# Attention scores with k's set-apart copies as weights, exponentials over two banks, and maxima a head group ahead, in a layer of attention and routed experts on 8 cores

## The chip, the cores and the metric

The program runs on the 8 NeuronCores of one Trainium2 chip. Each core handles 2 of the 16 sequences and nothing passes between the cores. The metric is the device time of the slowest core in microseconds: 198.06 us is the median of 3 runs of the kernel before (196.32 to 198.45).

## The reference

For x of 16 sequences x 512 positions x 128 features:

```
xn  = layernorm(x)
out = x + attention(xn) + experts(xn)
attention: q, k, v = xn Wq' + bq, xn Wk' + bk, xn Wv' + bv      (16 heads of 8 features)
           scores = q k' / sqrt(8) + slope[head] * (key - query), minus infinity for key > query
           y = softmax(scores) v;   y Wo' + bo
experts:   gates = sigmoid(xn Wg'); 32 experts in 4 groups, the 2 best groups, their 8 best experts,
           weights normalised and times 2.5; each expert silu(xn G') * (xn U') D', inner width 64;
           plus one shared expert of inner width 128
```

All data are float32.

## The kernel before

**Tiling.** A core has B = 2 sequences (batches) of S = 512 positions, TILES = 4 tiles of 128. Experts are taken in pairs: with the shared expert UNITS = 17 units a batch, 34 in all. The 16 heads are taken in groups of PER = 4, so NG = 8 head groups on a core, group n being heads of batch n // 4. Each engine has its instructions in one order written out by hand; engines meet through semaphores alone.

**The steps.** `schedule` makes one step k for each of the 34 units. In a step PE projects the unit's gate and up parts in three passes each (`project_unit`, `three_passes`, L938 to L941: high times high, low times high, high times low in the rounded type fp32r), and does the down projection (`down`, L1006, plain fp32) of units whose hidden part has been weighed. ScalarE takes the gate's silu (`gate`, L471), DVE multiplies it by the up part (`hide`, L741), POOL multiplies by the routing weight (`weigh`, L384), whose rows SP fetches in chunks of 2 units through a ring of 4 (`spread_weights`, L308). Other work hangs on given steps through constants: the routing of a batch on DVE (`ROUTING_AT`, L665 to L735, begun for batch 1 at step 12 after `logits` on PE and `gate_tanh` on ScalarE), the projections of k and q (`QK_AT`), of values (`VALUES_AT`), the copies set apart (`K_APART_AT`, `Q_APART_AT`), and the maxima of group 0 (`MAXIMA_AT`).

**k and q.** ScalarE adds the bias (L511) and rounds (L513), POOL takes the difference as the low part (`split_qk`, L389), and SP copies the 32 rows of a head group three times into `kq_rows` (`fill_rows`, L318: high, low, high of k against high, high, low of q), three transfers a group. Rows 96 to 127 hold fixed rows from memory (loaded once by POOL, L395): the ALiBi terms, room for the maxima, and steps that keep scores above the diagonal low. `kq_rows` has room for 4 groups; batch 1's rows are fetched in the attention stage.

**Set apart.** A matmul over 128 rows would mix the 4 heads of a group. So a copy of k with all rows but those of head j set to zero is made for each j (`k_apart`), and the same of q (`q_apart`), each copy a 128x512 multiplication by a column of a constant. DVE, POOL and ScalarE share them (L763, L410, L570, L493). They lie over the expert weights that are no longer needed.

**Maxima.** For the softmax a bound per query and head is taken: `maxima(n, r)`, r = 0 to 4, each two 128x512 matmuls (10 blocks, weights q_rows, moving k_apart) and one more for each block on the diagonal (L1024, 4 in all) into two banks; DVE reduces the two banks in one instruction (`maximum`, L784 and L786); DVE merges and splits them in high and low (`split_maxima`); PE transposes (`turn_maxima`); ScalarE writes them into q_rows (`move_maxima`, L485, four casts).

**Scores.** `scores(n, p)` makes one 128x512 block: keys of tile kb as weights (k_rows), queries of tile qb of the four heads as moving side (q_apart), 10 blocks a group, in two PSUM banks in turn. `exponentials(n, p)` takes the exponential of one bank (L562) into `weights`, which lies over the hidden units. POOL clears the triangle of the block on the diagonal (`clear_diagonal`, L434, 4 a group; in the last group PE adds a mask instead, L1058). `multiply(n, kb)` makes products with the values (L1083, plain fp32, 32 columns of weights a head), then ScalarE moves the sums (L577), PE transposes them, DVE divides (L812, L815).

**Order in a group.** In iteration n of the loop PE does scores(n, 0 to 9), maxima(n+1, 2 to 4), turn_maxima(n+1), maxima(n+2, 0 and 1), and the products, the last one (kb = 3) after the next group's second score. The q copies of n+1 come after move_maxima(n+1), and scores(n+1, 0) waits for all four. The last group has banks of its own for half the products, so that the end runs in two halves (`half_*`).

## Time and profile before

| | |
|---|---|
| median of 3 runs | 198.06 us (196.32 to 198.45) |
| the profiled execution: its own time | 196.72 us |
| its span (slowest core), range over the cores | 195.0 us (192.7 to 195.0) |
| PE busy | 176.7 us (91%), 872 matmuls |
| DVE busy | 128.7 us (66%) |
| ScalarE busy | 103.5 us (53%) |
| POOL busy | 111.6 us (57%) |
| chain that ended last, by engine | PE 63%, DVE 19%, ACT 7%, issue 4%, DMA 3% |
| read from memory | 13.35 MB |

The span runs from the first to the last instruction of one execution; the run's time has 1.7 us around it. Busy time is a sum over stages that differ: routing and units up to 45 us, units and down projections to 105, then the head groups. The chain of waits tells, from the end back, what each step waited for.

### The profile page before, as it was taken

How to read it: one execution, taken by the hardware profiler on the slowest of the kernel's cores; microseconds unless marked ns; L12 is line 12 of the kernel's file. 1: busy time of each engine (PE TensorE's matmuls, PEld its weight loads, DVE VectorE, ACT ScalarE, POOL GpSimd, SP SyncE). 2: the span in 40 equal slices, each digit the busy share in tenths (PEclk: the TensorE clock that was granted, in tenths of full speed). 3: DMA queues.
4: the chain of work that ended last, by engine and by line, in shares of the span. 5: the costliest groups of instructions: out<-in, count | busy, mean ns of one | idle time of the engine just before them, and what ended most of it. 6: DMA issues, size and time to landing. Idle time of an engine off the chain costs nothing.

```text
span 195.0 us, 2726 instructions; the slowest of 8 cores (192.7 to 195.0 us)
## 1 busy us (share of the span) xinstructions
PE 176.7 (91%) x872; PEld 107.8 (55%) x872; DVE 128.7 (66%) x263; ACT 103.5 (53%) x203; POOL 111.6 (57%) x117
## 2 busy tenths in 40 slices
PE   5795878997999979999999999999998999998993
PEld 2274545864775646666666554646464557462442
DVE  1439999998533385354585299798888887885202
ACT  2385434563123241312355358787877876877860
POOL 3649411028942999972556717869695949534200
PEclk9998799999999999999999999999999999999999
DMA  4899500079989257992000003031301201000001
GB/s 116 213 300 219 169 2 0 30 208 235 235 201 241 69 174 197 211 219 62 0 0 3 0 0 73 10 63 21 74 6 37 49 0 54 5 0 0 0 3 54
DMA packets 11750, 17.32 MB, mean 89 GB/s; under 512 B 1976, under 2 KB 5432, under 8 KB 11576
## 3 DMA queue, kind: packets, MB, share of 16 engines
q1 hardware_dynamic: 11688, 16.63, 34.5%
q0 software_dynamic: 48, 0.52, 1.2%
q8 instruction: 7, 0.11, 0.2%
q14 instruction: 7, 0.06, 0.1%
HBM read 13.35 MB, written 0.66 MB: 72 GB/s over the span
## 4 chain that ended last, share of the span: by engine, by line
PE 63%; DVE 19%; ACT 7%; issue 4%; DMA 3%; SPq 2%; DVEq 0%; ACTq 0%
PE sums_ps L1006 14%; PE score_pair L1056 10%; DVE gate_up L763 7%; PE sums_ps L1083 6%; PE quad L1035 5%; PE quad L939 5%; PE quad L941 5%; PE quad L940 5%; ACT kq_rows L485 3%; DMA raw<-in_wu 3%; PE quad L1024 3%; PE misc_ps L935 2%; ACT hidden L562 2%; DVE hidden L741 2%; PE score_pair L1035 1%
## 5 line engine op out<-in xcount | busy, mean ns | idle before, releaser
L562 ACT ACTIVATE hidden<-score_pair 128x512 f32<-128x512 f32 x76 | 43.7, 597 | 18.8 <-PE score_pair L1056 16.6
L384 POOL TENSOR_TENSOR hidden<-hidden,raw 128x512 f32<-128x512 f32 x32 | 40.9, 1304 | 13.1 <-DVE hidden L741 10.6
L471 ACT ACTIVATE hidden<-quad 128x512 f32<-128x512 f32 x34 | 20.4, 600 | 50.5 <-PE quad L941 50.4
L741 DVE TENSOR_TENSOR hidden<-quad,hidden 128x512 f32<-128x512 f32 x34 | 23.3, 689 | 27.2 <-PE quad L941 23.9
L939 PE MATMUL quad<-xt_hi,gate_up 128*128 128x512 f32 x66 | 34.4, 521 | 6.0 <-DVE hidden L741 6.0
L786 DVE TENSOR_REDUCE parts<-quad 128x4 f32<-128x1024 f32 x28 | 33.9, 1222 | 8.0 <-PE quad L1035 7.7
L410 POOL TENSOR_TENSOR gate_up<-kq_rows,const 128x512 fp32r<-128x512 f32 x31 | 33.5, 1097 | 3.2 <-ACT kq_rows L485 3.2
L1056 PE MATMUL score_pair<-gate_up,kq_rows 120*128 120x512 f32 (+1 forms) x76 | 31.9, 452 | 3.0 <-DVE gate_up L763 2.7
L1006 PE MATMUL sums_ps<-hidden,wd 128*128 128x512 f32 x68 | 32.8, 592 | 0.0
L434 POOL TENSOR_SCALAR_AFFINE_SELECT hidden<-hidden 128x512 f32<-128x512 f32 x28 | 17.8, 634 | 21.7 <-ACT hidden L562 21.7
L941 PE MATMUL quad<-xt_lo,gate_up 128*128 128x512 f32 x66 | 26.6, 403 | 0.0
L940 PE MATMUL quad<-xt_hi,gate_up 128*128 128x512 f32 x66 | 26.5, 402 | 0.0
L1035 PE MATMUL quad<-gate_up,kq_rows 120*128 120x512 f32 x70 | 23.9, 409 | 0.1
L1056 PEld LDWEIGHTS score_pair<-gate_up,kq_rows 120*128 120x128 f32 (+1 forms) x76 | 13.9, 190 | 16.4 <-ACT hidden L562 6.8
L1083 PE MATMUL sums_ps<-hidden,values 128*32 128x256 f32 (+3 forms) x240 | 21.4, 437 | 0.4 <-ACT hidden L562 0.4
L763 DVE TENSOR_SCALAR gate_up<-kq_rows,const 128x512 fp32r<-128x512 f32 x22 | 19.5, 927 | 2.9 <-ACT kq_rows L485 2.5
L939 PEld LDWEIGHTS quad<-xt_hi,gate_up 128*128 128x128 f32 x66 | 12.7, 193 | 15.5 <-DVE hidden L741 9.3
L1006 PEld LDWEIGHTS sums_ps<-hidden,wd 128*128 128x128 f32 x68 | 12.6, 189 | 7.5 <-issue 4.9
L940 PEld LDWEIGHTS quad<-xt_hi,gate_up 128*128 128x128 f32 x66 | 12.8, 194 | 5.8 <-issue 4.1
L1035 PEld LDWEIGHTS quad<-gate_up,kq_rows 120*128 120x128 f32 x70 | 13.2, 190 | 3.3 <-issue 1.0
L374 POOL TENSOR_TENSOR gate_up<-raw,gate_up 128x512 fp32r<-128x512 f32 (+2 forms) x10 | 10.9, 1114 | 6.4 <-ACT gate_up L450 6.4
L941 PEld LDWEIGHTS quad<-xt_lo,gate_up 128*128 128x128 f32 x66 | 12.7, 192 | 3.0
(138 smaller groups left out, 200.7 us busy)
## 6 DMA issues: line engine op xcount, KB each, us to landing
raw<-wt_rows SPq DMA_DIRECT2D x32, 256.0 KB, 5.0
kq_rows<-kq_split SPq DMA_DIRECT2D x24, 128.0 KB, 3.1
wd<-in_wd SPq DMA_DIRECT2D x1, 1088.0 KB, 12.9
raw<-in_wg SPq DMA_DIRECT2D x3, 256.0 KB, 6.7
raw<-in_wu SPq DMA_DIRECT2D x3, 256.0 KB, 7.9
x_rows<-in_x SPq DMA_DIRECT2D x2, 256.0 KB, 4.8
kq_rows<-in_fixed POOLq DMA_DIRECT2D x1, 512.0 KB, 10.8
out<-result SPq DMA_DIRECT2D x1, 256.0 KB, 2.3
```

The source lines that it names most:

```text
L384: pool.tensor_tensor(slot, slot, spread[:, c % SPREAD_RING, r % CHUNK, :], ALU.mult).then_inc(weighted, 1)
L410: pool.tensor_tensor(out[n % 2][:, j, :], rows[n % GROUPS].bitcast(F32), mask, ALU.mult).then_inc(done, 1)
L562: act.activation(weights[:, kb, :, qb * P:(qb + 1) * P], bank("score", n, p).rearrange("p (j q) -> p j q", j=PER), ACT.Exp).then_inc(score ...
L763: V.tensor_scalar(out[n % 2][:, j, :], rows[n % GROUPS].bitcast(F32), const[:, own + j:own + j + 1], None, ALU.mult).then_inc(done, 1)
L786: V.tensor_reduce(out[:, (4, 5, 3, None, 2)[r], :], ps.rearrange("p i (j k) -> p j i k", j=PER), AX.XY, ALU.max, negate=True).then_inc(don ...
L939: pe.matmul(out, lhs[0], rhs[0], start=True, stop=False)
L940: pe.matmul(out, lhs[1], rhs[0], start=False, stop=False)
L941: return pe.matmul(out, lhs[0], rhs[1], start=False, stop=True)
L1006: pe.matmul(ffn_ps[:, :], wd[:, tile(u)], hidden[:, k % HIDDEN_RING, :], start=u == 0, stop=u == UNITS - 1).then_inc(summed, 1)
L1035: last = pe.matmul(out.rearrange("p (j k) -> p j k", j=PER), q_rows[g][0:ROWS, tile(qb)], k_apart[n % 2][0:ROWS, :, tile(kb)], start=True, ...
L1056: last = pe.matmul(out.rearrange("p (j q) -> p j q", j=PER), k_rows[n % GROUPS][rows, tile(kb)], q_apart[n % 2][rows, :, tile(qb)], start= ...
L1083: last = pe.matmul(out[32 * j:32 * j + 32, (first - start) * P:(end - start) * P], values[:, b, at:at + 32], weights[:, kb, j, first * P:e ...
```

## The change

**Scores.** k_apart takes the weights' side and q_rows, whole, the moving side: there is no q_apart any more. `scores(n, i)`, i = 0 to 5, is (kb, h): key tile kb (0, 1, 2) and heads 2h and 2h + 1, one bank for each head. For kb = 0 it is 512 columns a head, for kb = 1 it is 384 and behind them the 128 columns of key tile 3, for kb = 2 it is 256. `exponentials(n, i)` takes both banks in one instruction (1,024, 1,024 or 512 columns) into `weights[n % 2]`, of which there are two now, laid out by SEGMENT.

**Pairs in turn.** Three pairs of banks serve scores and maxima alternately; a use waits for the one before it on its pair. In the steps k, q, values and the maxima of groups 0 and 1 all use the third pair (list `BESIDE`).

**Maxima.** All of group 1's stand in the steps (29 to 33); iteration n of the loop does maxima(n+2, 0 to 4) between its scores. DVE merges them; POOL splits them (DVE for group 0). POOL makes all k copies from group 2 on, one group further ahead, in four places.

**k and q.** The scale goes into Wq beforehand. ScalarE adds the bias and rounds in one instruction; DVE makes the low part in one (`split_kq`); POOL has no part in it. They stand in steps 10 and 12 (batch 0), 18 and 20 (batch 1) on all three engines. `kq_rows` has room for all 8 groups, the fixed rows are loaded twice, and SP fetches a batch's twelve transfers in a row at steps 13 and 21. POOL's weighing waits for at least 15 hidden units.

**Masks.** The fixed steps are two to a tile, at 44 and 88 positions; POOL clears the diagonal in the last group too, and the clearing of kb = 1 and 3 waits for the fourth exponential.

```diff
-SCORES = [(kb, qb) for kb in range(TILES) for qb in range(kb, TILES)]
+SEGMENT = [0, 512, 1024, 896]
+COLUMNS = 1280
+MULTIPLY = [0, 1, 3, 2]
+SCORES = [(0, 0), (0, 1), (1, 0), (1, 1), (2, 0), (2, 1)]
...
-        kq_rows = held("kq_rows", [P, GROUPS, 2, S], F32R)
+        kq_rows = held("kq_rows", [P, NG, 2, S], F32R)
...
-        k_apart = [gate_up[:, :, n * S:(n + 1) * S] for n in range(2)]
-        q_apart = [gate_up[:, :, n * S:(n + 1) * S] for n in range(2, 4)]
+        k_apart = [gate_up[:, :, n * S:(n + 1) * S] for n in range(4)]
...
+        pairs = [quad[:, 0:2, :], quad[:, 2:4, :], score_pair[:, :, :]]
...
-        SPLIT_ATTENTION_AT, QK_AT, VALUES_AT, ROWS_AT = 10, ((12, 13), (19, 21)), (17, 18), (12, 13, 15, 18)
-        K_APART_AT, MAXIMA_AT, MAX_TURN_AT, Q_APART_AT = ((21, 22, 22, 22), (25, 29, 33, 31)), (23, 24, 25, 27, 28), 30, (31, 31, 30, 31)
+        SPLIT_ATTENTION_AT = 8
+        BESIDE = [(10, ("kq", 0, 0)), (12, ("kq", 0, 1)), (16, ("values", 0)), (18, ("kq", 1, 0)), (20, ("kq", 1, 1)), (21, ("values", 1))]
+        BESIDE += [(k, ("max", 0, i)) for i, k in enumerate((23, 24, 25, 26, 27))]
+        BESIDE += [(k, ("max", 1, i)) for i, k in enumerate((29, 30, 31, 32, 33))]
+        TURN_AT = 29
+        ROWS_AT = (13, 21)
+        K_APART_AT = (20, 21, 21, 22)
...
+        slots = []
+        for n in range(NG - 1):
+            for i in range(NS):
+                slots.append(("score", n, i))
+                if n + 2 < NG and i < NM:
+                    slots.append(("max", n + 2, i))
+        USES += [(i % 3, use) for i, use in enumerate(slots)]
+        USES += [((2, 1)[i % 2], ("score", NG - 1, i)) for i in range(NS)]
...
-                pool.wait_ge(hidden_full, k + 1)
+                pool.wait_ge(hidden_full, max(k + 1, LAG))
...
+            set_apart(2, range(PER))
+            split_maxima(1)
+            for n in range(NG):
+                set_apart(n + 3, (0,))
                 clear_diagonal(n, 0)
-                k_set_apart(n + 2, [1, 2])
+                set_apart(n + 3, (1,))
                 clear_diagonal(n, 1)
+                clear_diagonal(n, 3)
+                set_apart(n + 3, (2,))
+                set_apart(n + 3, (3,))
                 clear_diagonal(n, 2)
-                q_set_apart(n + 1)
-                clear_diagonal(n, 3)
+                if n + 2 < NG:
+                    split_maxima(n + 2)
...
+                act.activation(kq_split[:, HI_OF[w], :].bitcast(F32R), pair("kq", b, w)[:, 0, :], ACT.Identity, bias=(bk, bq)[w][:, 0:1]).then_inc(kq_rounded, 1)
...
+                act.activation(weights[n % 2][:, 2 * h:2 * h + 2, SEGMENT[kb]:SEGMENT[kb] + width], pair("score", n, i)[:, :, 0:width], ACT.Exp).then_inc(act_free, 1)
...
+                V.scalar_tensor_tensor(lo, pair("kq", b, w)[:, 0, :], (bk, bq)[w][:, 0:1], hi, ALU.add, ALU.subtract).then_inc(dve_free, 1)
...
+            def scores(n, i):
+                kb, h = SCORES[i]
+                out = take_pair("score", n, i)
+                if i == 0:
+                    pe.wait_ge(misc_free, MISC_FREE["max", n])
+                blocks = [(kb, 0)] + ([(3, 3 * P)] if kb == 1 else [])
+                for block, (t, at) in enumerate(blocks):
+                    for j in range(2):
+                        last = pe.matmul(out[:, j, at:at + S - t * P], k_apart[n % 4][:, 2 * h + j, tile(t)], q_rows[n][:, t * P:], start=block == 0, stop=(t, at) == blocks[-1])
+                last.then_inc(pair_full, 1)
```

PE's loop after (down projections of the last units stand whole before it):

```
for n in 0..6:  scores 0, maxima(n+2, 0), scores 1, multiply(n-1, 2), maxima(n+2, 1), turn_maxima(n+1),
                scores 2, maxima(n+2, 2), scores 3, turn_sums(n-1) (ffn of batch 1 for n = 0),
                multiply(n, 0), maxima(n+2, 3), scores 4, multiply(n, 1), maxima(n+2, 4), scores 5,
                (heads of batch 0), multiply(n, 3), (output projection of batch 0)
group 7:        scores 0, multiply(6, 2), scores 1, scores 2, turn_sums(6), scores 3, multiply(7, 0),
                scores 4, multiply(7, 1), scores 5, half_turn_sums(0), multiply(7, 3), multiply(7, 2), ...
```

ScalarE in a group: exponentials 0 and 1, move_sums(n-1), move_maxima(n+1), exponentials 2 to 5. DVE: maximum(n+2, 0 to 2), divide(n-1), maximum(n+2, 3 and 4), merge_maxima(n+2).

## Rows read from the trace of the kernel before

**Rows 1.** Busy us by stretch: PE, loads, DVE, ACT, POOL; clock, DMA, GB/s.
```profile
80.00:105.00 25.00, 25.00 (x92) 16.48 (x90) 14.11 (x20) 9.23 (x18) 14.59 (x12) 1.00 0.33 81
130.16:140.12 9.96, 9.52 (x61) 5.39 (x62) 8.45 (x13) 7.76 (x16) 7.79 (x9) 1.00 0.19 40
```

**Rows 2.** Chain of waits, attention stage: start us, us, what.
```profile
111.62 0.47 PE quad L1035 x2
...
120.23 0.50 PE score_pair L1056
...
121.20 0.23 PE score_pair L1056
...
121.79 0.43 PE score_pair L1056
...
171.15 0.50 PE score_pair L1056
...
181.09 0.50 PE score_pair L1056
...
189.24 0.38 ACT sums_t L584
```

**Rows 3.** Order of time, PE: start us, us, what [idle before].
```profile
130.16 0.50 PE L1056 MATMUL score_pair<-gate_up,kq_rows 128*128 128x512 f32 x1 [0.44 <-DVE gate_up L763]
```

**Rows 4.** Chain of waits, output projection of batch 0.
```profile
160.35 1.09 PE misc_ps L1101 x8
```

**Rows 5.** Groups by shape, 105 to 195 us: total us, mean ns.
```profile
L562 ACT ACTIVATE hidden<-score_pair 128x512 f32<-128x512 f32 x76 | 43.7, 597 | 18.8 <-PE score_pair L1056 16.6 <-PE score_pair L1024 1.2
L786 DVE TENSOR_REDUCE parts<-quad 128x4 f32<-128x1024 f32 x28 | 33.9, 1222 | 8.0 <-PE quad L1035 7.7 <-PE quad L1024 0.3
L410 POOL TENSOR_TENSOR gate_up<-kq_rows,const 128x512 fp32r<-128x512 f32 x31 | 33.5, 1097 | 3.2 <-ACT kq_rows L485 3.2
...
L434 POOL TENSOR_SCALAR_AFFINE_SELECT hidden<-hidden 128x512 f32<-128x512 f32 x28 | 17.8, 634 | 21.7 <-ACT hidden L562 21.7
...
L485 ACT CAST kq_rows<-misc_ps 8x128 fp32r<-8x128 f32 x28 | 7.2, 256 | 0.4
...
L584 ACT COPY sums_t<-sums_ps 128x256 f32<-128x256 f32 x1 | 0.4, 373 | 0.0
```

**Rows 6.** Order of time, DVE and POOL, routing of batch 1.
```profile
38.80 0.23 DVE L668 TENSOR_SCALAR th<-th 128x128 f32<-128x128 f32 x1 [0.21 <-ACT th L460]
...
41.98 1.23 DVE L701 TENSOR_TENSOR net<-net 128x16 f32<-128x16 f32 x1
43.24 0.17 DVE L702 TENSOR_TENSOR net<-net 128x16 f32<-128x16 f32 x1
...
41.87 1.30 POOL L389 TENSOR_TENSOR kq_split<-passing,kq_split 128x512 fp32r<-128x512 f32 x1 [7.65 <-ACT kq_split L513]
...
45.88 1.27 POOL L384 TENSOR_TENSOR hidden<-hidden,raw 128x512 f32<-128x512 f32 x1
```

**Rows 7.** Order of time, PE, prologue; one stretch of the busy table.
```profile
18.23 0.79 PE L939 MATMUL quad<-xt_hi,gate_up 128*128 128x512 f32 x1 [2.10 <-DVE hidden L741]
18.82 0.63 PE L940 MATMUL quad<-xt_hi,gate_up 128*128 128x512 f32 x1
...
44.99 0.50 PE L939 MATMUL quad<-xt_hi,gate_up 128*128 128x512 f32 x1 [1.56 <-DVE hidden L741]
...
18.00:20.00 2.00, 1.77 (x4) 1.48 (x5) 1.99 (x4) 0.00 (x0) 1.84 (x2) 0.56 0.94 305
```

**Rows 8.** Order of time, PE, first maxima.
```profile
73.43 0.47 PE L1035 MATMUL score_pair<-gate_up,kq_rows 120*128 120x512 f32 x1 [1.37 <-DVE gate_up L763]
```

**Rows 9.** Order of time, ScalarE, first exponential.
```profile
105.54 1.28 ACT L562 ACT_TABLE_LOAD   x1 [0.62 <-PE score_pair L1056]
```

**Rows 10.** SP's transfers; landing times of the weight rows.
```profile
45.98 5.79 SPq L318 DMA_DIRECT2D kq_rows<-kq_split  x9
...
DMA to landing us min/median/max: 3.6/5.0/8.0
```

More of the change, by code:

```diff
@@ L56 @@
 ROWS = R_ALIBI + 4 * PER
-STEP = P // (P - ROWS)
 NG = B * GROUPS
@@ L393, in _ @@
             split_w(0)
-            pool.dma_start(kq_rows[R_MAX:, :, :, :], dram["fixed"]).then_inc(fixed_in, 16)
+            for b in range(B):
+                pool.dma_start(kq_rows[R_MAX:, b * GROUPS:(b + 1) * GROUPS, :, :], dram["fixed"]).then_inc(fixed_in, 16)
             for c in range(1, len(W_CHUNKS)):
@@ L524, in _ @@
                 gate(k)
-                for b in range(B):
-                    for w in range(2):
-                        if k == QK_AT[b][w] + 1:
-                            round_qk(2 * b + w)
+                for at, use in BESIDE:
+                    if k == at and use[0] == "kq":
+                        round_kq(*use[1:])
                 if k == XT1:
@@ L609, in _ @@
             move_sums(n - 1)
-            for p in range(2, 9):
-                exponentials(n, p)
+            for i in range(2, NS):
+                exponentials(n, i)
             half_moves(0)
-            exponentials(n, 9)
             half_moves(1)
@@ L758, in move_values @@
                 bias = bv[:, :].rearrange("p (h d) -> p h d", d=DH).unsqueeze(1).to_broadcast([P, TILES, HEADS, DH])
-                V.tensor_tensor(out, bank("values", b).rearrange("p (t h d) -> p t h d", t=TILES, d=DH), bias, ALU.add).then_inc(score_free, 1)
-            def set_apart(n, js, rows, own, out, done):
-                for j in js:
-                    V.tensor_scalar(out[n % 2][:, j, :], rows[n % GROUPS].bitcast(F32), const[:, own + j:own + j + 1], None, ALU.mult).then_inc(done, 1)
@@ L765, in q_set_apart @@
[L765 to L781 removed]
+                V.tensor_tensor(out, pair("values", b)[:, 0, :].rearrange("p (t h d) -> p t h d", t=TILES, d=DH), bias, ALU.add).then_inc(dve_free, 1)
@@ L858, in _ @@
                     break
-                if k - 1 in MAXIMA_AT:
-                    maximum(0, MAXIMA_AT.index(k - 1))
-                if k - 1 == MAXIMA_AT[-1]:
-                    split_maxima(0)
                 hide(k)
+                for at, use in BESIDE:
+                    if k == at and use[0] == "kq":
+                        split_kq(*use[1:])
+                    if k == at and use[0] == "values":
+                        move_values(*use[1:])
+                    if k == at and use[0] == "max":
+                        maximum(*use[1:])
+                        if use[2] == NM - 1:
+                            merge_maxima(use[1])
+                            if use[1] == 0:
+                                split_maxima(0)
+                for j in range(PER):
+                    if k == K_APART_AT[j]:
+                        set_apart(0, j)
                 for at, piece, b in beside:
@@ L1014, in project_values @@
             def project_values(b):
[L1015 to L1017 removed]
+                out = take_pair("values", b)
                 for i in range(TILES):
[L1019 to L1024 removed]
+                    last = pe.matmul(out[:, 0, tile(i)], xt_raw[:, b, tile(i)], wv[:, :], start=True, stop=True)
@@ L1082, in multiply @@
                         at = (kb * HEADS + g * PER + j) * (DH + 1)
-                        last = pe.matmul(out[32 * j:32 * j + 32, (first - start) * P:(end - start) * P], values[:, b, at:at + 32], weights[:, kb, j, first * P:end * P],
-                                         start=kb == 0, stop=kb == end - 1)
+                        column = SEGMENT[kb] - kb * P
+                        last = pe.matmul(out[32 * j:32 * j + 32, (first - start) * P:(end - start) * P], values[:, b, at:at + 32], weights[n % 2][:, j, column + first * P:column + end * P],
+                                         start=kb == 0, stop=kb == (2 if end == TILES else end - 1))
                 last.then_inc(multiplied, 1)
@@ L1127, in _ @@
             for _ in range(WARM):
-                pe.matmul(score_ps[0], values[:, 0, 0:P], values[:, 0, 0:S], start=True, stop=True)
+                pe.matmul(score_pair[:, 0, :], values[:, 0, 0:P], values[:, 0, 0:S], start=True, stop=True)
             pe.wait_ge(const_in, 16)
```

466 lines of the change are left out of this document (185 added, 281 removed).

## The prediction

> **What bounds the kernel now.** I read the busy table by stretch first: from 80 to 105 us the matmul engine is busy throughout, at the full clock, and in a steady head group it is busy 9.52 of 9.96 us while DVE (8.45), ScalarE (7.76) and POOL (7.79) have slack [rows 1]. The chain of waits gives the landmarks: the group loop begins at 111.62, group 1's first score at 120.23, group 6's at 171.15, group 7's at 181.09, the last move of sums at 189.24 [rows 2]. Last, the matmul stream: at the end of each group it stands 0.44 us until DVE has set q apart [rows 3]. With the pipeline's lead of some 0.25 (a matmul in a stream starts 0.23 after the last and shows 0.40), a group holds about 9.96 - 0.44 - 0.25 = 9.25 us of PE work. So the change's removal of the q copies frees at most 0.7 us a group; the rest must come from elsewhere.
>
> **Steady groups (1 to 5).** Removed: four copies of q a group. New chain: maxima come a whole group ahead, so nothing in a group waits for its own. PE keeps 14 matmuls of maxima; the ten 512-column score matmuls (0.23 each [rows 2], 2.33) become four of 512, four of 384, four of 256 and four of 128, the same 5,120 columns in 16 pieces. No fp32r matmul under 512 columns is in this trace. Bounds: by columns alone +0; at the full 0.23 for each piece 16 x 0.233 - 2.33 = +1.4. The nearest row is the output projection, 128 columns with a weight load each: 1.09 / 8 = 0.136 [rows 4]. I take 0.136 for the eight short ones and 0.18 for the 384s: 0.93 + 0.71 + 1.09 = 2.73, +0.40. Group: 9.25 + 0.40 = 9.65.
> By the Trainium skill (TensorE: Matmul & The Clock Gate, Back-to-back issue gap) a stream of load and matmul with 128 columns runs at about 81 ns a pair; the trace's 136 ns differs, and by the page the forecast would be about 2 us lower.
> Is PE still last? ScalarE: 512 columns take 0.597, 256 take 0.373 [rows 5], so an extra 256 costs 0.225 and 1,024 about 1.05 (bounds: 1.0, and 1.2 for two separate ones). Four of 1.05, three of 0.60 (one is the move of sums) and four casts of 0.26 are 7.0. DVE: five reductions of 1.22, and 0.7 for dividing and merging, are 6.8. POOL: four k copies at 1.10, four clearings at 0.63 and two small splits are about 7.5. With three pairs a use waits for the one three back; walking a group with these durations, the tightest place is the fourth score pair, 0.1 us late behind DVE's second reduction. PE sets it. Before, groups 1 to 5 took 171.15 - 120.23 = 50.92, five times 9.95 and 1.2 for the output projection between; after, 5 x 9.65 + 1.2 = 49.45. **-1.5.**
>
> **Prologue.** POOL's split of k and q becomes one DVE instruction, placed inline. At step 12 ScalarE rounds q before it does the second batch's tanh, and DVE splits q before the routing. The walk, from the logits to the routing's first instruction (38.80 [rows 6]; the logits ended 0.34 before it): the logits end 1.18 later, since k's projection (three matmuls and a switch, 0.78) and the attention weights' split on DVE (0.40, moved from step 10 to 8 and so ahead of the batch's normalisation) now stand before them; q's projection 0.76; ScalarE with bias 0.7; DVE's split 0.6. In all 1.18 + 0.76 + 0.73 + 0.60 - 0.34 = +2.93. POOL's weighing now waits for the fifteenth hidden unit, 48.7 instead of 45.88 [rows 6]; PE asks for the first weighed units near 52.7, so that costs nothing while PE itself comes no earlier. Against the +2.93, the routing's L701 took 1.23 beside POOL's 1.30 us split, where its neighbour L702 takes 0.17 [rows 6]; that split is gone, -1.06. PE stands for this routing at 44.99 already [rows 7], so nothing hides it: **+1.9.**
> The Trainium skill (SBUF — State Buffer, Who interferes with whom) says that a DVE instruction with two SBUF inputs contends with a GpSimd instruction that reads SBUF; the trace agrees, 1.23 against 0.17. By that rule the new small merges of maxima, beside POOL's k copies, may each take about 1.2; they are a group ahead and off the path.
> PE's idle there grows from 1.56 to some 3.1. After an idle of 1.56 the clock held; after one of 2.10, at 18.23, matmuls took 0.63 instead of the usual 0.40 and the granted clock of 18 to 20 us was 0.56 on average, that is mostly 1.2 of 2.4 GHz [rows 7]. Nearest to 3.1 is the 2.10: some three us at half speed, in which PE does eight matmuls or so at twice 0.23 (+1.8), part of it under the wait for the next hide. Bounds 0 and +2; I take **+1.0.**
>
> **First k copies.** DVE made three of them in one step, and PE stood 1.37 (with the lead, 1.5) before the first maxima [rows 8]. They are spread over steps 20 to 22: **-1.5.** The queue behind them on DVE (k=21: hide 0.69, values 0.69, two copies of 1.2) is 3.8 in a 4.1 us step, so no hide is late.
>
> **Work moved across the loop's start.** All of group 1's maxima now stand among the FFN steps: 14 x 0.233 = +3.3; leaving before the loop: four scores 0.9 and five matmuls of maxima 1.2. **+1.2.** PE is full there, so every matmul counts.
>
> **Iteration 0.** ScalarE used to load the exponential's table (1.28 [rows 9]) under the last down projections. Now the first score comes after them. From its start: full at 0.7, table to 2.0, exponential to 3.1; PE has filled the other two pairs by 1.5 and stands until 3.1. ScalarE goes on: second exponential 4.0, ffn sums 4.6, maxima of group 1 5.65, then exponentials to 6.7, 7.6, 8.4. PE: maxima 3.1 to 3.8, third score pair 3.9 to 4.6, maxima to 5.1, fourth to 5.9, ffn transposes (they share a bank with the maxima moved at 5.65) 6.3, first product 7.3, four matmuls of maxima 8.3, fifth score pair 8.6, product 9.3, maxima 10.1, sixth 10.4, last product 10.8. It was 120.23 - 111.62 = 8.6: **+2.2.** POOL, after its last weighing, makes four copies for group 2 (4.2); they end 6.4 after the last unit, just as PE has done six down projections and one score pair and asks for them: nothing, with no cover left.
>
> **Group 6** has no maxima left; ScalarE sets it. First exponential at 0.76, two of them, the sums, the maxima of 7, and two more end at 6.2; then the clearing on POOL (0.64), products with k block 1 at 6.9, and behind these in PE's order the last score pair at 7.65. Next group's start at 8.4, where it was 9.94: **-1.5.**
>
> **Group 7.** PE no longer adds the masks; POOL clears. Score pair 1 stands in PE's order behind group 6's last product, which waits for the last exponential and its clearing (1.1 in). Two pairs alternate, so each score waits for the exponential two back. The walk: exponentials end 1.8, 3.4, 4.8, 6.25, 7.2; clearing 6.9; products 7.0 to 7.75; last score full 8.3; exponential 8.9; clearing 9.6; after the half turn, products to 10.6. The move of the second half's sums starts at 10.6 instead of 189.24 - 181.09 = 8.15: **+2.5.** What follows it is unchanged.
>
> **DMA.** The fixed rows are fetched twice (0.5 MB more, one POOL issue), landing before anything needs them. SP now issues batch 1's twelve row transfers at step 21 in a row: 5.79 / 9 = 0.64 each [rows 10], 7.7 us in which no weight rows are sent. The ninth chunk then lands near 85, its unit is weighed by 86.3, and PE wants it at about 86: 0, with its cover used up.
>
> **Sum.** -1.5 + 1.9 + 1.0 - 1.5 + 1.2 + 2.2 - 1.5 + 2.5 = +4.3. The profiled execution took 196.72 (span 195.0 and 1.7 around); 201.0 after. The median of the runs is 198.06, 0.7% above that execution; on its scale 202.4.
>
> **Rivals.** (1) **Faster.** The first matmul after a product takes 0.43 of the chain (121.79) where one in the stream takes 0.23 (121.20) [rows 2]. If that is the handshake for a single bank and not the product's own end, the new order, with three pairs in turn and one wait for two banks, drops it along with the like delay ahead of each product: five places of 0.3 in each of five groups, -7.5: 194.9. For it: those rows. Against: before 130.16 the bank had long been free, and the matmul shows 0.50 all the same [rows 3]. It decides if a group comes under 9.0. 16%. (2) **About the same.** Short matmuls cost their columns alone (-2.0) and the clock holds in the prologue (-1.0): 199.4. 20%. (3) **Slower still.** Short fp32r matmuls cost as much as long ones: +1.0 a group for five groups: 207.4; half of that if only the 128-column ones do. Nothing in the trace excludes it. 15%. (4) The row transfers at step 21 hold up the weight rows: landing takes 3.6 to 8.0 us [rows 10]; at the slow end PE stands about 3: 205.4. 8%. Forecast 41%.
>
> **Numbers.** A measurement tells about 1% from no change: under 196.1 is faster, over 200.0 slower. From the cases: faster 0.16, the first; same 0.23, the second and the near edge of the forecast's own spread; slower 0.61, the rest. The range, 196.5 to 206.5, reaches from the top of the first case to the near half of the third.
>
> **What would show it.** Groups 1 to 5 at 9.6 to 9.7 apart; L701's like at 0.17 and the up projection of unit 15 near 46.9; an exponential of two banks at 1.05; PE idle for the table at iteration 0; a last group of 10.6. A steady period under 9.2, or a last group under 9, would make the forecast wrong.

## The result and the profile after

The changed kernel takes **208.5 us** (median of 4 runs, 207.07 to 209.42), the kernel before on the same chip 197.19 (4 runs, 196.32 to 198.45). The ratio is 1.056, 95% interval 1.046 to 1.066. The forecast was 202.4 with a range to 206.5: right about the sign, too low by 6. The profiled execution of after took 209.42 with a span of 207.7 on its slowest core, core 7; before, 196.72 and 195.0. So 12.7 us of span are to be found. In some executions, whatever the kernel, one die's cores, or both dies', run their matmuls at a lower granted clock and the time is some per cent longer: whole times and ratios below leave these out, and periods are read on a core at the full clock.

The page of after, parts 1 and 2 (busy us, share, instructions; then tenths of full clock in 40 slices of the span):

```profile
PE 184.1 (89%) x916; PEld 116.5 (56%) x916; DVE 119.2 (57%) x235; ACT 93.8 (45%) x161; POOL 103.0 (50%) x125
...
PEclk9998899995999999999999999999999999999975
```

The clock dips three times. The dip around 20 us is that of [rows 7]; the one in slice 10 (47 to 52 us) and the one at the very end are new. The stretches, busy us of PE, loads, DVE, ACT and POOL, then the granted clock; core 7:

```profile
46.00:54.00 8.00, 7.00 (x21) 5.61 (x22) 5.05 (x20) 0.60 (x1) 5.10 (x5) 0.57 1.03 236
142.70:153.30 10.60, 10.37 (x70) 6.04 (x69) 6.96 (x9) 6.75 (x12) 6.92 (x10) 1.00 0.00 0
...
200.00:207.70 7.70, 4.41 (x22) 2.68 (x14) 1.31 (x5) 1.12 (x3) 0.00 (x0) 0.50 0.11 34
```

The second row is one steady head group: 10.60 us where [rows 1] had 9.96. PE looks 98% busy and every other engine has become idler; a reader of busy shares would call this PE-bound and stop. The chain of waits of the same core says otherwise (start us, us, what), one group boundary:

```profile
146.23 0.66 PE quad L994 x2
146.88 0.24 PE quad L996
147.13 0.02 issue
147.15 1.24 DVE parts L758
148.39 0.04 issue
148.43 0.73 PE quad L994 x2
149.16 0.48 PE score_pair L1012 x2
149.64 0.57 PE sums_ps L1037 x8
150.21 0.67 PE quad L994 x2
150.87 0.25 PE quad L996
151.12 0.02 issue
151.14 1.24 DVE parts L758
152.38 0.04 issue
152.42 0.79 PE quad L1012 x4
```

Twice a group the chain leaves PE for a reduction of maxima (L758 on DVE). The first frees the pair that held maxima 4 for the next group's maxima 0; the second frees the pair of maxima 1 for score pair 3. The reductions end hardly later than PE would have asked (half_reduce measures by how much). But a wait costs more than its length: the two matmuls behind it take 0.73 in the chain, the two of an unbroken stream 0.47.

Where the 12.7 went, by landmarks of core 7 after against core 0 before [rows 2, 3, 7]:

| stretch | before | after | difference | forecast |
|---|---|---|---|---|
| start to the loop | 111.62 | 115.45 | +3.8 | +2.6 |
| iteration 0 | 8.6 | 11.0 | +2.4 | +2.2 |
| groups 1 to 5 | 50.9 | 54.6 | +3.7 | -1.5 |
| group 6 | 9.9 | 9.0 | -0.9 | -1.5 |
| group 7 to its last move of sums | 8.2 | 10.8 | +2.7 | +2.5 |
| from there to the end | 5.8 | 6.8 | +1.0 | 0 |

### The profile page after: what moved, and what is told of

It is laid out like the page before. It is cut to its first block, busy times and chain, and to the rows that moved or that the text cites. A ratio compares the mean times of both kernels' runs of the same rounds, so it can differ in the third digit from the quotient of the medians.

```text
span 207.7 us, 2759 instructions; the slowest of 8 cores (203.8 to 207.7 us)
## 1 busy us (share of the span) xinstructions
PE 184.1 (89%) x916; PEld 116.5 (56%) x916; DVE 119.2 (57%) x235; ACT 93.8 (45%) x161; POOL 103.0 (50%) x125
## 3 DMA queue, kind: packets, MB, share of 16 engines
q0 software_dynamic: 96, 1.05, 2.4%
## 4 chain that ended last, share of the span: by engine, by line
PE 67%; DVE 15%; ACT 7%; issue 4%; DMA 3%; SPq 2%; POOL 1%; ACTq 0%; DVEq 0%
PE sums_ps L975 14%; PE sums_ps L1037 8%; DVE parts L758 6%; PE quad L908 6%; PE quad L910 5%; PE quad L909 5%; PE quad L994 5%; PE score_pair L994 5%; PE quad L1012 5%; DMA raw<-in_wu 3%; ACT hidden L549 3%; PE score_pair L1012 2%; PE misc_ps L904 2%; PE quad L996 2%; PE score_pair L996 2%
## 5 line engine op out<-in xcount | busy, mean ns | idle before, releaser
L758 DVE TENSOR_REDUCE parts<-quad 128x4 f32<-128x1024 f32 x16 | 19.4, 1225 | 12.5 <-PE quad L996 6.5
L416 POOL TENSOR_TENSOR gate_up<-kq_rows,const 128x512 fp32r<-128x512 f32 x24 | 24.6, 1039 | 0.0
L758 DVE TENSOR_REDUCE parts<-score_pair 128x4 f32<-128x1024 f32 x16 | 19.6, 1222 | 3.5 <-PE score_pair L996 2.8
L402 POOL TENSOR_SCALAR_AFFINE_SELECT other_weights<-other_weights 128x512 f32<-128x512 f32 x16 | 10.0, 635 | 22.3 <-ACT other_weights L549 22.3
L1012 PE MATMUL quad<-kq_rows,gate_up 128*128 128x512 f32 (+3 forms) x82 | 19.8, 342 | 0.8 <-DVE parts L758 0.7
L402 POOL TENSOR_SCALAR_AFFINE_SELECT hidden<-hidden 128x512 f32<-128x512 f32 x16 | 10.0, 635 | 17.5 <-ACT hidden L549 17.5
L549 ACT ACTIVATE other_weights<-quad 128x1024 f32<-128x1024 f32 (+1 forms) x15 | 13.1, 884 | 10.5 <-PE quad L1012 10.5
L1012 PEld LDWEIGHTS quad<-kq_rows,gate_up 128*128 128x128 f32 x82 | 13.8, 189 | 7.0 <-DVE parts L758 2.9
L549 ACT ACTIVATE hidden<-quad 128x1024 f32<-128x1024 f32 (+1 forms) x16 | 14.1, 891 | 7.9 <-PE quad L1012 7.9
L975 PEld LDWEIGHTS sums_ps<-hidden,wd 128*128 128x128 f32 x68 | 12.7, 193 | 8.6 <-issue 6.0
L994 PE MATMUL quad<-gate_up,kq_rows 120*128 120x512 f32 x40 | 15.0, 441 | 1.6 <-ACT hidden L549 1.4
## 6 DMA issues: line engine op xcount, KB each, us to landing
raw<-in_wu SPq DMA_DIRECT2D x3, 256.0 KB, 12.7
```

What stands on the lines that cost most here:

```text
L416: pool.tensor_tensor(k_apart[n % 4][:, j, :], k_rows[n].bitcast(F32), mask, ALU.mult).then_inc(k_apart_full[n % 4], 1)
L549: act.activation(weights[n % 2][:, 2 * h:2 * h + 2, SEGMENT[kb]:SEGMENT[kb] + width], pair("score", n, i)[:, :, 0:width], ACT.Exp).then_in ...
L758: V.tensor_reduce(out[:, (4, 5, 3, None, 2)[r], :], ps.rearrange("p i (j k) -> p j i k", j=PER), AX.XY, ALU.max, negate=True).then_inc(dve ...
L975: pe.matmul(ffn_ps[:, :], wd[:, tile(u)], hidden[:, k % HIDDEN_RING, :], start=u == 0, stop=u == UNITS - 1).then_inc(summed, 1)
L994: last = pe.matmul(out[:, i, :].rearrange("p (j k) -> p j k", j=PER), q_rows[n][0:ROWS, tile(qb)], k_apart[n % 4][0:ROWS, :, tile(kb)], st ...
L1012: last = pe.matmul(out[:, j, at:at + S - t * P], k_apart[n % 4][:, 2 * h + j, tile(t)], q_rows[n][:, t * P:], start=block == 0, stop=(t, a ...
```

## The experiments

The period of a head group is here the time from one turn of the maxima to the next, on one core. A product is `multiply(n, kb)`, named by kb; a return is PE's change from a product back to 512-column (or other wide) matmuls.

**q_at_13: project the second example's q one step later.** Theory: it stood ahead of the routing, on the path.

```
-  (12, ("kq", 0, 1))
+  (13, ("kq", 0, 1))
```

> The changed kernel with one constant altered: q of batch 0 is projected, rounded and split at step 13 instead of 12, so that ScalarE's tanh and DVE's routing of batch 1 no longer stand behind it. Theory P (the prologue's loss is this order, and the slow clock that follows PE's idle of 3.05 us): the routing starts 1.7 us earlier, PE's idle falls to about 1.3 us, the clock holds, the matmuls from 47 to 53 us take 0.40 instead of 0.63; 1.8 + 2.6 = 4.4 us less, about 204.1 us against 208.5. Rival Q (the clock falls there whatever the order, from the low activity of the routing): 1.8 us less only, 206.7. Rival R (the wait comes back one step later, as DVE splits q before the expert search): nothing.

206.27 (4 runs), ratio 1.042 (1.034 to 1.050): 2.2 less than after by the times, 2.9 by the ratios. Order of time of PE, core 1, with the idle time ahead of each:

```profile
45.37 0.50 PE L908 MATMUL quad<-xt_hi,gate_up 128*128 128x512 f32 x1 [1.20 <-DVE hidden L714]
47.91 0.50 PE L908 MATMUL quad<-xt_hi,gate_up 128*128 128x512 f32 x1 [0.87 <-DVE hidden L714]
```

In after there is one wait of 3.05 there; here two short ones. The granted clock between 46 and 54 us was 1.00 on all eight cores; in after seven of eight had fallen (0.57 to 0.79; core 6 stayed at 1.00). The loop's first turn of the maxima came at 114.22 to 116.69 on the eight cores (median 115.6), where after had 116.83 to 119.34 (median 118.3): 2.7 earlier. It was less than the 4.4 of theory P since the second wait is new: DVE splits q where the expert search was already late.

**half_reduce: the reductions read half of the keys.** The kernel leaves out half of each maximum; its work on DVE is 0.69 instead of 1.23 a reduction, everything else stays. It tells the two theories of the long period apart: reductions on the path (D), or PE's own short matmuls (S).

```
-  ps.rearrange("p i (j k) -> p j i k", j=PER)
+  ps.rearrange("p i (j k) -> p j i k", j=PER)[:, :, :, 0:P // 2]
```

> The changed kernel, with DVE reducing only half of the keys in each maximum (the output's bound is then not the true one; nothing else is left out): a reduction takes about 0.65 instead of 1.23 us. Theory D (a steady group is 10.6 us because PE waits twice a group for a reduction to free a pair: the one of maxima 4 ahead of the next maxima 0, and the one of maxima 1 ahead of score pair 3): the period of groups 1 to 5 falls to 9.7 to 9.9 us, the whole to about 204. Rival S (the sixteen short matmuls are what costs): period stays at 10.6. Rival A (ScalarE's long exponentials hold the pairs): period falls by less than 0.3.

Its two executions, 221.92 and 222.69, give no whole time to compare. The period of core 1 (clock 0.998, span 198.6) is 9.82 to 9.84 from group 2 on, in after 10.57 to 10.59. Its chain is PE alone; the same boundary as above:

```profile
138.52 0.43 PE score_pair L994
...
141.33 0.23 PE quad L996
141.56 0.23 PE score_pair L1012 x2
141.79 0.36 PE sums_ps L1037 x8
142.15 0.66 PE quad L1012 x2
142.81 0.47 PE quad L994 x2
...
145.32 0.52 PE quad L1012 x4
145.85 0.52 PE score_pair L994 x2
```

From the end of maxima 4 to maxima 0 PE works 1.25 (0.23 + 0.36 + 0.66); with the long reduction it is 1.31 (147.12 to 148.43), so it is 0.06 late, and the two matmuls behind take 0.26 more. From maxima 1 to score pair 3, the same way (151.12 to 152.42 in after): 1.16 of work against 1.30, 0.14 late, and 0.79 instead of 0.52. Together 0.06 + 0.26 + 0.14 + 0.27 = 0.73 of the 0.77. **Theory D is shown**, and rival A, the long exponentials, is out with it. This run also shows what S was worth: four matmuls of 384 and 128 columns take 0.52, two of 256 take 0.23. Per group the 16 score matmuls take 4 x 0.23 = 0.93 for the 512s, 2 x 0.52 = 1.04 for the 384s with the 128s and 2 x 0.23 = 0.46 for the 256s: 2.43 where the ten before took 2.33, +0.10.

**products_moved: product 2 behind maxima 1, product 1 behind maxima 4.** It gives both reductions cover with the work at hand.

```
-  multiply(n - 1, 2); maxima(n + 2, 1)
+  maxima(n + 2, 1); multiply(n - 1, 2)
...
-  multiply(n, 1); maxima(n + 2, 4)
+  maxima(n + 2, 4); multiply(n, 1)
```

> The changed kernel with two products moved in PE's order alone: multiply(n-1, 2) behind maxima(n+2, 1), and multiply(n, 1) behind maxima(n+2, 4), so that PE has work while DVE reduces. Theory D: both waits for a reduction vanish (0.4 and 0.5 us), the period falls from 10.6 to about 9.8 us, the whole by 4 us to about 204.5. Rival S (short matmuls): nothing. Rival E (a wait for an exponential takes the place of the one removed, as the scores come earlier): the period falls by 0.4 at most, 206.5.

Ratio 1.059 (1.048 to 1.071), period 10.50 to 10.52 on core 1: under 0.1 a group gained, and nothing in the time (208.93, the median of three). The chain of core 1 shows what took the reduction's place:

```profile
144.33 0.67 PE quad L1012 x2
...
145.08 1.03 ACT other_weights L549
146.12 0.04 issue
146.16 0.73 PE quad L994 x2
```

Maxima 1 take the pair of score pair 0. With product 2 no longer ahead of them they wait for exponential 0 instead. Product 2 was the cover of that exponential.

**table_early: the first score pair ahead of the last three down projections.** Then ScalarE's table load and first exponential lie beside PE's work.

```
 for at, k in enumerate(range(first_down, ALL_UNITS)):
+    if at == 3: scores(0, 0)
     down(k)
```

> The changed kernel with score pair 0 of group 0 issued before the last three down projections instead of behind them. Theory T (iteration 0 loses the exponential's table load, 1.28 us, and PE's wait of 1.4 us behind it): the wait goes, 1.2 to 1.5 us less, about 207.1 us. Rival W (ScalarE is behind in iteration 0 anyway because of the ffn sums and the maxima, so PE waits for it later): 0.3 us or less.

One execution stands for the time, 206.76. Order of time of core 1, after and then this kernel:

```profile
114.06 1.03 PE L1012 MATMUL quad<-kq_rows,gate_up 128*128 128x512 f32 x2
115.17 1.28 ACT L549 ACT_TABLE_LOAD   x1 [6.47 <-PE quad L1012]
117.54 0.73 PE L994 MATMUL quad<-gate_up,kq_rows 120*128 120x512 f32 x2 [1.39 <-ACT hidden L549]
120.99 1.07 PE L1037 MATMUL sums_ps<-hidden,values 128*32 128x512 f32 x8
```

```profile
110.53 1.03 PE L1012 MATMUL quad<-kq_rows,gate_up 128*128 128x512 f32 x2
111.65 1.28 ACT L549 ACT_TABLE_LOAD   x1 [3.90 <-PE quad L1012]
118.68 1.07 PE L1037 MATMUL sums_ps<-hidden,values 128*32 128x512 f32 x8
```

The wait of 1.39 is gone; the first product comes 2.3 earlier, of which 0.95 was there before the edit's place (this core ran that much ahead). 1.36 is the edit's. On all eight cores the time from group 0's turn of the maxima, in the steps, to group 2's, in iteration 1, is 30.2 against 31.5 to 31.6, 1.4 less.

**order2: product 0 ahead of score pair 3, product 1 behind maxima 4, product 2 left.** Each reduction gets a cover that no other wait needs.

```
   maxima(n + 2, 2)
+  multiply(n, 0)
   scores(n, 3); turn_sums(n - 1)
-  multiply(n, 0)
   maxima(n + 2, 3); scores(n, 4)
-  multiply(n, 1)
   maxima(n + 2, 4)
+  multiply(n, 1)
```

> The products stand where they give the reductions time: in groups 1 to 5 product 0 comes ahead of score pair 3 (whose banks wait for the reduction of maxima 1) and product 1 behind maxima 4 (whose reduction the next group's first maxima wait for); product 2 stays between score pair 1 and maxima 1. Theory D (two reductions a group stand on TensorE's path, and nothing else does): the period falls from 10.59 to between 9.83 (the period with the reductions halved) and 10.05 (one more change from a product back to 512-column matmuls, 0.20 each), so 5 groups give 2.7 to 3.8 and the time is about 205.2. Rival E (as where both products were moved: another wait takes the place, here that for the mask of product 0 or for the sums of the group before): the period stays at 10.4 or more and the time at 207.5 to 208.5.

Two executions stand for the time, 206.18 and 205.88 (product 0 is moved in groups 1 to 5 alone). The period is 10.04 to 10.07 on every core, from group 2 on. 0.53 a group is back. Of the 0.22 left to half_reduce's 9.82 I had expected a return from a product to long matmuls. The chain, core 1, shows another thing:

```profile
134.15 0.66 PE quad L1012 x2
134.81 0.00 issue
134.81 0.70 PE score_pair L994 x2
```

Maxima 0 take 0.70 with a break of zero length ahead of them: they start from a standstill, 0.23 lost. Their other wait is for POOL's k copies (L416), which end at 134.67 in this group; combo2, below, has that wait by name. That it is the one here, no run tests by itself.

**tail: score 5 ahead of product 1 in groups 6 and 7, score 1 ahead of the product of the group before.**

> In the last two groups, which have no maxima between their score pairs, score pair 5 goes ahead of product 1, and in the last group score pair 1 ahead of the product before it. Theory T (there TensorE waits for masks of ScalarE's exponentials, 0.52 and 0.44 at product 1 and 0.39 at the last group's first scores, and the last exponential with its mask ends 1.2 to 1.5 late): the last two groups take 1.5 to 2.3 less, time about 206.6. Rival U (the order is bound by TensorE's own work there, or the exponentials queue behind each other): under 0.5 less, time 208 to 208.5.

```
-  multiply(n, 1); scores(n, 5)
+  scores(n, 5); multiply(n, 1)
...
-  multiply(n - 1, 2); scores(n, 1)      (group 7)
+  scores(n, 1); multiply(n - 1, 2)
```

One execution stands for the time, 205.11, 3.4 under after. On core 6, with the full clock in both kernels, from group 6's turn of the maxima to the last move of sums: 24.31 against 26.69, 2.4 less, just over the forecast's 1.5 to 2.3. The other 1.0 of the single time isn't placed.

**combo: the four repairs together.**

> Four repairs together: the q projection one step later (measured -2.2 alone), the first score pair ahead of the last down projections (the table load behind them; 1.4 earlier first product on the core compared), the products placed as in order2, the last groups as in tail. If they add up as forecast: 208.5 - 2.2 - 1.4 - 3.2 - 1.8 = 199.9, a ratio to the kernel before of about 1.013. If the repaired order is not worth its forecast: 203 or more.

198.76 (12 runs), ratio 1.002 (0.999 to 1.005). The four take 9.7 off, a little more than their forecast sum of 8.6, and by the ratios all of the 5.6% that the change had cost but 0.2. The granted clock between 46 and 54 us is 1.00 on all eight cores, where order2, without the moved q projection, has 0.57 to 0.79 on six.

**before_copies: the kernel before, its first maxima a step later.** Written to price the stall of [rows 8] by itself.

```
-  MAXIMA_AT = (23, 24, 25, 27, 28)
+  MAXIMA_AT = (24, 25, 26, 27, 28)
```

> The kernel before with its first two maxima one step later each (steps 24 and 25 instead of 23 and 24), nothing else. If the stall of 1.37 at the first maxima is on the path to the end, the time falls by 1.2 to 1.5, to 195.8, ratio 0.993. If it's filled from elsewhere (a later wait of the same chain): same within 0.3.

198.20 (12 runs), ratio 0.998 (0.995 to 1.002): nothing that can be told. The profiled execution of the kernel *before* says why, once more than one core is asked. Spans by core, then the busy row of the stretch from 60 to 80 us, core 0 and then core 7:

```profile
core 0: 195.0 us, clock 0.991
core 4: 194.9 us, clock 0.982
core 7: 194.6 us, clock 0.973
```

```profile
60.00:80.00 20.00, 18.63 (x64) 11.42 (x63) 10.70 (x15) 6.06 (x11) 16.24 (x13) 1.00 0.68 168
60.00:80.00 20.00, 19.90 (x67) 12.15 (x67) 11.44 (x15) 6.43 (x12) 15.54 (x13) 1.00 0.69 165
```

Only core 0 stood 1.37 for the copies. On the other seven PE has no wait in that stretch, and core 4, without the stall, is 0.1 behind core 0. In this execution the stall was worth 0.1 us to the slowest core, not 1.5. It isn't a fixture either: before_routing, below, has the copies and the maxima where the kernel before has them, and none of its eight cores stood more than 0.21 for them.

**combo2: combo with fewer returns, a later output projection and spread routing.**

```
-  maxima(n + 2, 1); turn_maxima(n + 1)
+  turn_maxima(n + 1); maxima(n + 2, 1)
...
-  multiply(n, 0); scores(n, 3); turn_sums(n - 1)
+  turn_sums(n - 1); multiply(n, 0); scores(n, 3)
...
-  routing at (12, 12, 12, 12, 12, 12, 12, 13, 13, 16, 17, 19)
+  routing at (12, 12, 12, 12, 13, 13, 13, 14, 14, 16, 17, 19)
...
   project_output of the first example: behind maxima 0 of the next group (as in combo4)
```

> The four repairs of the kernel called combo (198.76) and three more: in groups 1 to 5 the turning of the maxima stands right behind product 2 and that of the sums right ahead of product 0, so that TensorE goes back from products or transposes to 512-column matmuls four times a group instead of six; the projection of the first example's output comes behind the next group's first maxima instead of waiting 0.52 for the moved heads; and the second example's routing is spread over steps 12 to 14 instead of seven pieces in step 12, where VectorE held TensorE 1.21 and then 0.88. Theory D (once the reductions are covered the period is TensorE's own work): the period falls from 10.05 by 2 x 0.20 to 9.65 or so, 5 groups give 2.0, the projection 0.5, the routing 1.0: 195.3, ratio to before about 0.985. Rival E (uncovered waits take the place: the sums must be turned behind ScalarE's move of the maxima, or maxima 1 wait for exponential 0): the period stays at 9.9 to 10.05 and only the projection and the routing count: 197.3.

201.78 (6 runs), ratio 1.016 (1.010 to 1.021): 3 worse than combo. The period is 10.90 to 10.92, worse even than rival E's. Order of time, core 1:

```profile
133.41 0.63 PE L904 MATMUL misc_ps<-const,sums_t 128*128 128x128 f32 x4 [0.26 <-ACT kq_rows L480]
...
140.32 0.70 PE L994 MATMUL quad<-gate_up,kq_rows 120*128 120x512 f32 x2 [0.18 <-POOL gate_up L416]
```

Two things failed. The reason for the edit was wrong: in order2's chain the matmul behind the four transposes takes 0.23, so transposes cost no return at all. And turning the sums ahead of product 0 and score pair 3, with its wait of 0.26, puts exponential 3 later: it starts 3.89 after score pair 2 (131.96 to 135.85) where in combo it starts 3.10 after it (133.98 to 137.08). POOL's clearings wait for that exponential, its k copies stand behind the clearings, and the next group's maxima 0 wait for the copies. This chain is read from the trace and was not taken apart further.

**combo3: combo2 with score pair 5 ahead of product 1.**

> As combo2, and score pair 5 ahead of product 1, so that products 1 and 3 follow each other: three returns a group to 512-column matmuls. It saves another 0.20 a group if score pair 5 needn't wait for the reduction of maxima 3 (which ends about 1.43 after maxima 3, with score pair 4 and maxima 4, some 1.3, between): period 9.5, time 194.5. If that reduction is late by more than the saving, the period is 9.7 or more and nothing is gained over combo2.

202.00 (6 runs), ratio 1.017 (1.012 to 1.023), period 10.90: the same as combo2. PE waits here 0.15 to 0.16 for the reduction of maxima 3, ahead of score pair 5, and gains nothing by the shorter stretch of products.

**before_routing: the kernel before with its routing spread.**

> The kernel before with the same spread of the second example's routing, nothing else. There VectorE's seven pieces in step 12 hold TensorE 1.56 (rows 7) at 44.99, and one of them is slow beside POOL (1.23, rows 6). If that wait is on the path to the end: 1.2 to 1.7 less, 196.2, ratio 0.992; if the wait turns up a step or two later: same within 0.3. Beside it stands what the same repair is worth in the changed kernel (combo2).

The ratio is 0.997 (0.991 to 1.002), which holds both no gain and the forecast's 0.992. It rests on three of thirteen executions; nine others took 199.67 to 200.57, too far above the fastest (196.62) to be counted, so a small loss isn't excluded. In the profiled execution (198.32) one wait of 1.92 to 1.94 stands on every core where the 0.22 stood, in place of the 1.56 and the 0.22; core 0:

```profile
45.98 0.61 PE L939 MATMUL quad<-xt_hi,gate_up 128*128 128x512 f32 x1 [1.93 <-DVE hidden L741]
46.39 0.63 PE L940 MATMUL quad<-xt_hi,gate_up 128*128 128x512 f32 x1
```

The wait moved; it did not go. And it now costs the clock: from 44 to 54 us the granted clock is 0.83 on six cores (all but 5 and 7), where the kernel before has 1.00 on all eight. From the matmul behind the wait to the transposes of the ffn sums in iteration 0 the six took 67.9 to 68.1, cores 5 and 7 took 66.1 and 66.2, so the fall costs 1.8. The edit gathered two waits into one long one and lost by it on most cores.

**combo4: combo's order in groups 1 to 5, four of its waits covered.**

```
   maxima(n + 2, 0)
+  project_output of the example before      (was at the end of the group before)
   scores(n, 1)
...
   group 6:  scores 3, multiply 0, turn_sums     (was scores 3, turn_sums, multiply 0)
   group 7:  scores 3, turn_sums                 (was turn_sums, scores 3)
   routing as in combo2
```

> The kernel called combo (198.76) with four waits of its own trace covered: the projection of the first example's output behind the next group's first maxima (0.52 <- ScalarE's moved heads), the second example's routing over steps 12 to 14 (in the kernel called combo2 one wait of 1.06 stood where 1.21 and 0.88 stood before), in group 6 product 0 ahead of the turning of the sums (1.30 <- ScalarE's move of the maxima), in group 7 score pair 3 ahead of it (0.60 <- ScalarE's copy of the sums). The order inside groups 1 to 5 is combo's, so the period stays at 10.05. If these waits are on the path and nothing takes their place: 0.5 + 0.8 + 1.0 + 0.4 = 2.7 less, 196.1, ratio to before 0.988. If each gives way to the next wait: under 0.8 less, 198.0 or more, no difference from before.

197.44 (median of 9 of the 12 executions), ratio **0.995** (0.992 to 0.998): 1.3 under combo by time and by ratio, where 2.7 was forecast. It is the only variant ahead of the kernel before, by half a per cent, which is less than the 1% that the prediction asks of a change. The period stayed at 10.05. The output projection gave 0.6 (11.12 instead of 11.71 over that group), the routing some 0.7 (the median over the cores of the first turn of maxima is 93.7 instead of 94.4, one execution each, and the cores spread by more than that), the last two groups 0.5 instead of 1.4, since another wait came forward in group 6, core 1:

```profile
174.64 1.06 PE L1037 MATMUL sums_ps<-hidden,values 128*32 128x512 f32 x8 [0.36 <-POOL hidden L402]
178.16 1.07 PE L1037 MATMUL sums_ps<-hidden,values 128*32 128x384 f32 x16 [1.11 <-POOL hidden L402]
```

These parts add up to 1.8, each read from single executions, against the 1.3 of the medians.

## Why the prediction was wrong

**The step that failed is the steady group, 9.65 forecast and 10.60 measured; over groups 1 to 5 that term was -1.5 and came out at +3.7.** Three parts:
- *The waits.* The text says that "the tightest place is the fourth score pair, 0.1 us late behind DVE's second reduction", and then counts it at nothing ("PE sets it"). The place was right and so was its size (0.14). What was wrong is the price: a late pair costs its lateness and a start from standstill, 0.27. The kernel before shows that start, as the 0.50 of the single matmul behind a wait [rows 3], and I had used it as the pipeline's lead in the old group and not in the new one. The second place, maxima 0 behind the reduction of maxima 4, my walk had missed; it is 0.06 late and costs 0.32. half_reduce shows both places, and order2 gives 0.53 of their 0.77 back.
- *PE's own work.* Forecast 9.65, measured 9.82. The short matmuls were over-priced (+0.40 taken, +0.10 measured: the 512s at 0.23 and the 256s at 0.115 are in proportion to their columns, and if the 384s are too, at 0.175, the 128s are left with 0.085), so the old group's PE work, which I took as 9.96 - 0.44 - 0.25 = 9.25, was too low by 0.47 for the new order. Returns make 0.40 of it: the long matmul behind a product starts 0.20 late. In the group of half_reduce this happens four times (138.52, 140.67, 142.15, 144.31), in the 9.25 it is counted twice:

```profile
131.72 0.43 PE score_pair L1056
...
136.15 0.45 PE score_pair L1056
```

  The old third return, behind the products with k blocks 1 and 2, lay under the wait for q's copies [rows 3]; I subtracted it with the restart, and taking the wait away only uncovered it. The fourth is new: those two products stood together before and are apart now. 0.07 isn't placed. By the Trainium skill (TensorE: Matmul & The Clock Gate, Back-to-back issue gap), a load with a matmul of 128 columns takes about 81 ns in a stream; the 0.085 here agrees, the 136 ns row that I took instead did not fit.
- *The output projection* of the first example took 1.6 with its group instead of 1.2, because PE waited for the moved heads there (0.52 in combo, and 0.6 back in combo4).

**The clock, +1.0 forecast.** The walk of the prologue was exact: the up projection of unit 15 came at 47.00 where 46.9 stood (46.3 to 47.1 over the cores), after an idle of 3.05 where "some 3.1" did, and the routing's addition beside which POOL used to split took 0.17 as forecast.

```profile
47.00 0.80 PE L908 MATMUL quad<-xt_hi,gate_up 128*128 128x512 f32 x1 [3.05 <-DVE hidden L714]
47.59 0.63 PE L909 MATMUL quad<-xt_hi,gate_up 128*128 128x512 f32 x1
```

The matmuls behind start 0.43 apart, as [rows 7] had it, for some 3.6 us, and the values' projection behind them took 1.71 of the chain where core 6, which kept its clock behind the same idle, has 0.89. Adding up the excess in the chains (0.30 for the first, eight more of 0.20, and 0.82) gives 2.7. But core 6 waited once more, for 0.21 and the restart behind it, which the slower matmuls of core 7 covered: from the matmul behind the idle to the loop core 6 took 66.25, core 7 68.45, so the fall cost 2.2. That is outside the bounds of 0 to 2: I had set the upper end from one stretch of PE matmuls alone. q_at_13, which broke the idle into two of 1.20 and 0.87, kept the clock and gave 2.7 in the loop's start.

**First k copies, -1.5: a misreading.** The stall was on the profiled slowest core only (before_copies). The forecast subtracted from the whole what seven of eight cores never had. It hid in the sum: against core 4 before (194.9, no stall, 46.23 to the loop start at 111.64), the same stretch after took 68.45 instead of 65.41, +3.0. With core 6 as the one at full clock, 2.2 of it is the clock and 0.8 is the moved work, for which 1.2 was forecast.

**What held.** The maxima moved over the loop's start and the row transfers at step 21: weight rows landed in a median of 6.5 us and PE was not held, so the fourth rival is out. Iteration 0, +2.2: +2.4, of which 1.40 is the named wait behind the table load (table_early). The split beside POOL is gone, and the trace has the merges of the maxima (L763) at 0.36 in the loop, beside POOL's clearing and not its copy, and at 0.17 just ahead of the loop, where 1.2 was thought possible. The Trainium skill's rule on two SBUF inputs beside GpSimd (SBUF — State Buffer, Who interferes with whom) holds in kind here, at 0.19 more, far from the 1.06 of [rows 6]. The rows tell where the size comes from: the DVE instruction ended with the POOL instruction that was already running. The merge went from 148.41 to 148.77 beside a clearing from 148.12 to 148.75, and the slow addition before from 41.98 to 43.21 beside a split from 41.87 to 43.17. The exponential of two banks takes 1.02 to 1.03 (1.05 forecast). Group 6 took 9.0 (8.4 forecast) and group 7 10.8 (10.6), 0.5 of which is the clock of this core, as below; tail shows that their cause is the walk's: the last score pair stood behind a product that waited for POOL.

**The end, +1.0, not forecast.** The chain behind the last move of sums is the same work as before, but the clock fell (0.50 from 200 us on, against 1.00 from 189 us on before): the eight matmuls of the output projection

```profile
203.27 1.72 PE quad L1076 x8
```

take 1.72 where the kernel before took 0.45 + 0.73 = 1.18. The longer waits of group 7 stand ahead of it (PE busy 7.51 of the 10 us before 200). Only cores 0, 5 and 7 show this fall (granted clock of their last 7 us 0.74, 0.50 and 0.50, on the others 0.88 to 1.00). Core 4, at 1.00, took 5.8 from its last move of sums to the end, as the kernel before did, and had a span of 206.3. From group 6's turn of the maxima to the last move core 7 took 27.20, core 6 with its clock held 26.69. So the fall made core 7 some 1.5 longer. Combo, with shorter waits there, has 0.88 to 1.00 on all eight; that the waits caused the fall was not tested by itself.

**The rivals.** The first (a group under 9.0) is refuted by 10.60 and by half_reduce's 9.82; the second was half right about the columns (+0.10) and wrong on the clock; the third gave 207.4, nearest to the result, by luck: its reason is not there, short matmuls are cheap.

## What to carry to other kernels

Price a wait at its lateness plus the restart of the stream, 0.23 to 0.27 us here, and when a wait is taken away, look for what lay under it (here a return of 0.20): with buffers in turn, 0.06 late twice a group is a visible loss, and busy shares hide it (98% busy in a group with 7% lost). Before a product or any filler is moved, list every wait that it covers: product 2 covered an exponential, and moved, it gave nothing, while two others did. And before a stall of the profiled core goes into the sum, look for it on the other cores: where the slowest of eight sets the time, a stall on one of them is worth its distance to the second slowest. The same goes for a fall of the clock.

## What of the hardware was not expected

A stream of fp32r matmuls pays nearly by columns at the full clock: two of 384 and two of 128 columns take 0.52, two of 256 take 0.23, two of 512 take 0.47. The first long matmul behind a product of 32-column weights takes 0.43 instead of 0.23, but the first behind four fp32 transposes takes 0.23. A small DVE instruction with two SBUF inputs took 0.36 or 1.23 instead of 0.17, up to the end of the POOL instruction beside it. And the same idle may or may not cost the clock: in after, seven cores of eight fell behind an idle of 3.03 to 3.05 at 46 to 47 us, and core 6 with the same idle kept 1.00; in before_routing 1.92 to 1.94 lowered it on six of eight, in the kernel before 1.56 on none, and in q_at_13 two idles of 1.20 and 0.87 on none.
